# Replanning the static engine orders of a macaron transformer kernel with other stage costs and priorities

## What was changed

It edits the planner's numbers only. No instruction of any stage is edited, and the dependences are the same; what differs in the program is the order of the stages on PE, ACT, DVE, POOL and SP, the banks that results take, and the waits that follow from those. The costs of the SP stages go up while the delay behind SP goes down; some costs of compute stages are moved; and nearly every bias has another value, with `TURN_TABLE` at 3.5 instead of 3.

```diff
-DELAY = {"PE": 200, "ACT": 210, "DVE": 130, "POOL": 70, "SP": 2400}
+DELAY = {"PE": 200, "ACT": 210, "DVE": 130, "POOL": 70, "SP": 1900}
...
-            add("load_y", s, g, "SP", 100, [old], age)
+            add("load_y", s, g, "SP", 700, [old], age)
...
-        add("i_stats", s, g, "DVE", 1040, source, age)
+        add("i_stats", s, g, "DVE", 1300, source, age)
...
-        add("hi", s, m, "ACT", 370, [("xT", s, m)], age)
-        add("lo", s, m, "DVE", 480, [("hi", s, m)], age)
+        add("hi", s, m, "ACT", 590, [("xT", s, m)], age)
+        add("lo", s, m, "DVE", 640, [("hi", s, m)], age)
...
-        add("v_shift", s, m, "SP", 150, [("v_out", s, m), lane("mix", lane2)], age)
+        add("v_shift", s, m, "SP", 1100 if m % TILES else 550, [("v_out", s, m), lane("mix", lane2)], age)
...
-        add("scores", s, m, "PE", 1250, [("qT", s, m), ("kT", s, m), ring_p], age, ["s0", "s1"])
+        add("scores", s, m, "PE", 1260, [("qT", s, m), ("kT", s, m), ring_p], age, ["s0", "s1"])
...
-        add("mix", s, m, "PE", 1350, [("pT1", s, m), ("v_shift", s, m), of("wo", two)], age, ["oT"])
-        add("oT", s, m, OT_ENGINE, 600, [("mix", s, m)], age)
-        add("wo", s, m, "PE", 910, [("oT", s, m)], age, ["y"])
+        add("mix", s, m, "PE", 1130, [("pT1", s, m), ("v_shift", s, m), of("wo", two)], age, ["oT"])
+        add("oT", s, m, OT_ENGINE, 490, [("mix", s, m)], age)
+        add("wo", s, m, "PE", 895, [("oT", s, m)], age, ["y"])
...
-        add("ff_shift", s, f, "SP", 300, [("attend", s, m + i) for i in range(GROUP)] + [over], age)
-        add("ff_stats", s, f, "DVE", 1040, [("ff_shift", s, f), ("ff_norm", *FF[n - 2]) if n >= 2 else None], age)
+        add("ff_shift", s, f, "SP", 3100, [("attend", s, m + i) for i in range(GROUP)] + [over], age)
+        add("ff_stats", s, f, "DVE", 1300, [("ff_shift", s, f), ("ff_norm", *FF[n - 2]) if n >= 2 else None], age)
...
-            add(f"hid{c}", s, f, "DVE", 680, [(f"gelu{c}", s, f), turns["hid"]], age)
+            add(f"hid{c}", s, f, "DVE", 665, [(f"gelu{c}", s, f), turns["hid"]], age)
...
-TURN_TABLE = 3
-BIAS = {"add_k": 1.5, "add_q": 2.5, "attend": -3.75, "down": 3.5, "exp0": 1.5, "exp1": 0.5, "ffT": -1.5,
...
+TURN_TABLE = 3.5
+BIAS = {"add_k": 1.25, "add_q": 2.75, "attend": -4.25, "down": 4, "exp0": 2.25, "exp1": 2, "ffT": 0.5, "ff_add": 3,
...
```

More of the change, by code:

```diff
@@ L241, in feed_forward @@
                 old = ("store", s, f - PASS // GROUP) if r else None
-                add("load_x", s, f, "SP", 100, [old], age - 8)
+                add("load_x", s, f, "SP", 700, [old], age - 8)
                 add("pass_out", s, f, "DVE", 620, [("ff_add", s, f), ("load_x", s, f)], age)
@@ L246, in feed_forward @@
                 add("pass_out", s, f, "DVE", 620, [("ff_add", s, f)], age)
-                add("store", s, f, "SP", 100, [("pass_out", s, f)], age)
+                add("store", s, f, "SP", 700, [("pass_out", s, f)], age)
     def global_group(self, s, g, f, age):
@@ L254, in global_group @@
         used = ("g_v", *G_GROUPS[n - 1]) if n else None
-        add("g_stats", s, g, "DVE", 1040, [("pass_out", s, f), ("g_norm", *G_GROUPS[n - 2]) if n >= 2 else None], age)
+        add("g_stats", s, g, "DVE", 1300, [("pass_out", s, f), ("g_norm", *G_GROUPS[n - 2]) if n >= 2 else None], age)
         add("g_rstd", s, g, "POOL", 1400, [("g_stats", s, g)], age)
@@ new lines @@
+BIAS = {"add_k": 1.25, "add_q": 2.75, "attend": -4.25, "down": 4, "exp0": 2.25, "exp1": 2, "ffT": 0.5, "ff_add": 3,
+        "ff_norm": 3, "ff_rstd": 3.75, "ff_shift": 4.25, "ff_stats": 0.5, "g_T": -2.25, "g_add": -4.5, "g_exp": -4,
+        "g_k": 0.5, "g_k_out": -4, "g_max": -3.75, "g_mix": -0.25, "g_norm": 1.75, "g_pT": 2.25, "g_q": -1.5,
+        "g_q_out": 2, "g_rstd": -5, "g_scores": 1.25, "g_stats": 0.75, "g_tp": 4.5, "g_v": 4, "g_v_out": -3.75,
+        "gelu0": -5.25, "gelu1": 6, "gelu2": -4.75, "hi": 3.75, "hid0": 4.75, "hid1": -0.5, "hid2": 2.25,
+        "i_norm": -5, "i_rstd": -2, "i_stats": 1.5, "inv": 3.25, "inv_out": -3.25, "inv_sum": -5, "k": 4.5,
+        "kT": 5.25, "lo": -0.5, "load_y": -0.75, "max0": -2.25, "max1": 2.75, "mix": 2, "nT": -2.75, "nT_lo": -5,
+        "oT": -3, "pT0": -4, "pT1": 3, "pass_out": -0.75, "q": 5.25, "qT": 3.25, "rope_q": 0.5, "roped": -0.5,
+        "scale": 3.25, "scores": -1.75, "sq_k": 0.75, "sq_q": 1.75, "store": -3.25, "sums": -1.25, "tk": -0.5,
+        "tp0": 1.75, "tp1": 1.5, "tq": -2.75, "up0": -1.25, "up1": -6, "up2": -4.25, "v": 5.5, "v_out": 2.75,
+        "v_shift": -0.75, "wo": -2.5, "xT": -2.75}
```

## What the kernel has to compute

```python
# x: (4 sequences, 1024 tokens, 128 features)
def _layer(x, ...):                       # 8 heads of 64, windows of 64 keys, look back one window
    h = shift_token(x)                    # second half of the features comes from the token before
    q, k, v = split(h @ wqkv)             # 128 -> 3 * 512
    q = l2norm(q) * qs; k = l2norm(k) * ksc
    q, k = rotary_xpos(q, k)
    x = x + local_attention(q, k, v) @ wo
    h = layernorm(shift_token(x)) * lg + lb
    a, g = split(h @ w1 + b1)             # 128 -> 2 * 341
    return x + (a * gelu(g)) @ w2 + b2

def ffn(x): return _layer(_layer(x, layer 0), layer 1)

x = x + 0.5 * ffn(_layernorm(x))
x = x + causal_attention(_layernorm(x), W_qkv)    # one head of 128, all 1024 keys
x = x + 0.5 * ffn(_layernorm(x))
```

## Where the time went without the edit

| what | before |
|---|---|
| median of 3 executions | 1530.45 us (1528.89 to 1534.82) |
| the profiled execution: its own time, span | 1533.16 us, 1531.4 us |
| granted TensorE clock, mean | 0.978 |
| PE (matmuls) busy | 1369.2 us, 89% |
| PEld (weight loads, beside PE) busy | 1119.7 us, 73% |
| DVE (VectorE) busy | 1249.3 us, 82% |
| ACT (ScalarE) busy | 1227.3 us, 80% |
| POOL (GpSimd) busy | 1043.3 us, 68% |
| chain that ended last, by engine | PE 31%, DVE 26%, ACT 20%, POOL 9%, issue 6%, SPq 4%, DMA 4% |

### Profiler output for the unedited kernel

One profiled execution on the slowest core, in us unless ns is written; L12 is line 12 of the kernel. 1 busy time (PEld: TensorE's weight loads), 2 busy tenths in 40 slices (PEclk: granted clock), 3 DMA queues, 4 the chain that ended last, 5 costly groups with the idle time before them and its releaser, 6 DMA issues.

```text
span 1531.4 us, 41083 instructions
## 1 busy us (share of the span) xinstructions
PE 1369.2 (89%) x15240; PEld 1119.7 (73%) x15240; DVE 1249.3 (82%) x2664; ACT 1227.3 (80%) x3896; POOL 1043.3 (68%) x768
## 2 busy tenths in 40 slices
PE   2798899999999999899989898999989999998985
PEld 2587777777877777777777776877777777777864
DVE  5887888879887988789778788978997888878682
ACT  2789888877887788788877888887778878998873
POOL 2887688846654777687766778765667558868471
PEclk9999999999999999999999999999999999999998
DMA  5111101101010101112111121100111111111111
GB/s 186 29 36 26 43 22 29 33 22 25 23 30 22 35 22 36 49 30 56 37 29 39 26 57 29 36 19 22 29 25 29 22 29 29 40 32 26 36 29 28
DMA packets 68594, 53.78 MB, mean 35 GB/s; under 512 B 39216, under 2 KB 51888, under 8 KB 68400
## 3 DMA queue, kind: packets, MB, share of 16 engines
q1 hardware_dynamic: 67536, 50.05, 13.7%
q10 hardware_dynamic: 864, 1.12, 0.2%
HBM read 9.20 MB, written 2.10 MB: 7 GB/s over the span
## 4 chain that ended last, share of the span: by engine, by line
PE 31%; DVE 26%; ACT 20%; POOL 9%; issue 6%; SPq 4%; DMA 4%; POOLq 0%; DVEq 0%; ACTq 0%
ACT probs L875 7%; PE bank L763 4%; POOL inv_norm L1146 3%; DMA shifted<-y 3%; DVE norm L1024 3%; DVE rope_a L1032 3%; PE bank L687 3%; DVE rope_a L1017 3%; DVE rope_b L1019 3%; PE bank L737 3%; PE bank L728 2%; POOL rope_a L1138 2%; PE bank L706 2%; DVE neg_max L1038 2%; ACT pT L882 2%
## 5 line engine op out<-in xcount | busy, mean ns | idle before, releaser
L875 ACT ACTIVATE probs<-bank,neg_max 128x128 f32<-128x128 f32 x1024 | 365.8, 387 | 40.2 <-DVE neg_max L1038 38.5
L1138 POOL TENSOR_TENSOR rope_a<-rope_a,rope_b 128x512 f32<-128x512 f32 x256 | 326.0, 1280 | 100.9 <-DVE rope_b L1019 100.8
L1146 POOL TENSOR_TENSOR inv_norm<-norm,minus_half 128x16 f32<-128x16 f32 x128 | 375.6, 2935 | 10.7
L1152 POOL TENSOR_TENSOR probs<-probs,inv_sum 128x1024 f32<-128x1024 f32 x128 | 243.8, 1905 | 178.4 <-DVE inv_sum L1044 178.3
L875 ACT ACTIVATION_READ_ACCUMULATOR probs<-bank,neg_max 128x1 f32 x1024 | 231.5, 226 | 0.0
L1017 DVE TENSOR_TENSOR rope_a<-bank,cos_t 128x512 f32<-128x512 f32 x256 | 174.1, 680 | 29.7 <-ACT squares L845 28.6
L679 PE MATMUL bank<-wqkv_lo,hT_hi 128*128 128x512 f32 x384 | 182.4, 475 | 13.2 <-DVE rope_b L1019 4.1
L1038 DVE TENSOR_REDUCE neg_max<-bank 128x4 f32<-128x512 f32 x256 | 169.8, 681 | 15.6 <-PE bank L706 14.2
L687 PE MATMUL bank<-ident,rope_a 128*128 128x128 f32 x1024 | 149.8, 283 | 28.2 <-DVE rope_a L1032 26.3
L1032 DVE TENSOR_TENSOR rope_a<-rope_a,bank 128x1024 f32<-128x1024 f32 x128 | 154.9, 1210 | 24.6 <-POOL rope_a L1138 13.2
L1019 DVE TENSOR_TENSOR rope_b<-bank,sin_t 128x512 f32<-128x512 f32 x256 | 174.2, 680 | 0.0
(11 more groups left out here) (123 smaller groups left out, 2958.9 us busy)
## 6 DMA issues: line engine op xcount, KB each, us to landing
v_even<-v_odd SPq DMA_DIRECT2D x240, 128.0 KB, 2.3
shifted<-y SPq DMA_DIRECT2D x32, 128.0 KB
shifted<-y SPq DMA_DIRECT2D x32, 112.0 KB
y<-in_x SPq DMA_DIRECT2D x8, 256.0 KB, 5.8
x<-in_x SPq DMA_DIRECT2D x8, 256.0 KB, 5.4
out_x<-x SPq DMA_DIRECT2D x8, 256.0 KB, 3.1
probs<-in_wqkv SPq DMA_DIRECT2D x1, 768.0 KB, 6.5
pT<-in_wqkv SPq DMA_DIRECT2D x1, 768.0 KB, 8.1
```

The source lines that it names most:

```text
L875: ins = act.activation(probs[:, shared_slot("local", s, m), i, :], b[:, c * P:(c + 1) * P], ACT.Exp, bias=neg_max[:, k % RING, i:i + 1], s ...
L1138: pool.tensor_tensor(rope_a[:, k % RING, cols], rope_a[:, k % RING, cols], rope_b[:, cols], ALU.add).then_inc((added_q, added_k)[j], 1)
L1146: pool.tensor_tensor(inv_norm[:, k % RING, :], norm2[:, k % RING, :], minus_half[:, :], ALU.pow).then_inc(inv_norm_ready, 1)
L1152: pool.tensor_tensor(probs[:, slot, :, :], probs[:, slot, :, :], inv, ALU.mult).then_inc(probs_ready, 1)
```

## Forecast, written ahead of the run

The prediction took TensorE to bound the kernel, with about 80 us of holes in the steady work. From 1530.5 us it took 12 for the shift's wait and 2.5 for other costs, added 4 for new waits: 1520 us, range 1503 to 1537.

## On the chip

The kernel needs nearly the same time, 0.45% less.

| | before | after |
|---|---|---|
| median of the executions timed together | 1531.73 us (1528.89 to 1535.34, 8 runs) | 1525.36 us (1522.35 to 1526.20, 8 runs) |
| ratio | | 0.9955, 95% interval 0.9941 to 0.9968 |
| the profiled execution: its own time, span | 1533.16 us, 1531.4 us | 1522.35 us, 1520.6 us |
| PE busy | 1369.2 us | 1363.9 us |
| DVE busy; span less busy | 1249.3 us; 282.1 us | 1252.4 us; 268.2 us |

The change makes the kernel 6.4 us faster by the medians; the ratio, 0.9955, puts it at 0.45% or 6.9 us. The profiled executions differ by 10.8 us, since the one of after is the fastest of its eight; so differences between two single profiles are good to a few microseconds only.

What follows compares the result with a forecast made beforehand.

Steps and rivals of the forecast that it cites:

- faster by over 0.5%: Whole kernel: the outcome class given the highest chance, 0.57.
- the middle class: Whole kernel: a time within 0.5% of the kernel before, given a chance of 0.25.
- the mechanism: VectorE's list: statistics placed too early for the shift's DMA; corrected SP costs put other work there, removing most of 37.7 us.
- TensorE's wait for the normalised rows: On TensorE, behind VectorE's stand for the shift's DMA: 26.0 us of waiting in the kernel before.
- a third of the wait reaches the end: VectorE's 37.7 us wait for the shift: since VectorE has slack, about 12 us reaches TensorE and the end.
- 4 us for the new waits of the fresh biases: All engines' lists: a fresh set of biases reshuffles all waits, and new ones add 4 us.
- every instruction stay: On TensorE: busy time stays about 1369 us; only the holes, the start and the drain can move.
- new in-order waits as the way to the slower side: Between ScalarE, GpSimd and TensorE: more holes than the shift gave back, about 1539 us; slower by over 0.5% had 0.18.
- costs and biases as separate terms: In the sum: 2.5 us off for the other costs and 4 us added for fresh biases, each counted by itself.
- the smaller cost corrections: Split, mix and output copy: costs move by 0.1 to 0.2 us each, small changes of order, 2 to 3 us.

## Looking back

### Why the prediction was right in its total and wrong in two terms

The prediction was 1520 us, within 1503 to 1537, with faster by over 0.5% as the likeliest outcome (0.57). Measured were 1525.36 us, 0.45% under the kernel before, so just inside the middle class, which had 0.25; the interval of the ratio, 0.9941 to 0.9968, reaches over the edge of that class at 0.995.

**The main cause of the measured outcome.** The planner had counted the feed-forward shift on SP too short (2.7 us for a transfer of over 4), and so VectorE, whose list is fixed, stood waiting for its DMA for 37.7 us. The replanned lists put other work there and left 4.4 us. That wait was worth about its full length: with the lists of before untouched and the statistics reading unshifted rows, which need no transfer (a kernel that leaves the right statistics out and only prices the wait), it took 1497.47 us against 1534.87, 37.4 us less. The new lists lost most of that again. With the wait out of both kernels, the new lists took 1521.23 us and the old ones 1497.47: some 26 us more (23.8 by the medians, 28 by the ratios to the kernel before). The two together, 33.3 us of wait removed and some 26 us given back, leave about 7 us of gain; 6.4 us were measured. That this closes is no separate proof: by the ratios, the 38 us of the wait, the 28 us given back and 3 us for what was left of the wait are steps that lead from the kernel before to the changed one, and such steps add up to its 7 us whatever their causes.

**Right: the mechanism.** It was read from the waits and the chain that the plan put the statistics too early, and that the new SP costs would move them. The wait went from 30 pieces to 2. Of TensorE's wait for the normalised rows, which the prediction set behind it, only 7.0 of 26.0 us went; it fell no further (20.0 us) in the kernel with the old lists and the wait out, so most of it had other causes.

**Wrong: a third of the wait reaches the end.** The prediction took 12 us of the 37.7, because VectorE had slack: it was busy 82% of the span. The whole wait measured 37.4 us, three times the forecast. The busy share was no measure of slack: the engine runs its list in order, so a wait at one entry holds up every later one, and the engines whose lists are interleaved with this one stand in turn. The Trainium skill says the same of the queue ("PSUM — Partial Sum Buffer", section "Engine vs sequencer instructions": "ScalarE/VectorE/GpSimdE queues are strict FIFO"); by that, nothing later in the queue fills a stalled entry's time, and the price of 37.4 us for 37.7 us of waiting agrees with it. With the wait out, TensorE's weight loads waited 28.2 us instead of 39.5 for VectorE's rotated rows, and ScalarE's softmax 25.9 instead of 38.5 for its row maxima. A part that the prediction had no term for is TensorE's clock. In the profiled executions 9.1 of the 33.2 us saved were shorter matmuls, at a mean granted clock of 0.986 against 0.978. At one such wait of the kernel before, the clock is seen to fall to its lower level, 1.2 GHz, while TensorE stood 3.36 us for the normalised rows, and to stay there for some 6 us. Whether the wait explains all of that clock was not shown.

**Wrong: 4 us for the new waits of the fresh biases.** It measured about 26 us, as the difference of new and old lists with the wait out of both. From the kernel before to the changed one, the rows of VectorE that grew are the wait of the residual adds for TensorE, from 51.6 to 64.9 us, of the gated product for ScalarE, 15.8 to 29.4, and of the row maxima for TensorE, 14.2 to 22.3. Some 8 of the 26 us are again longer matmuls at a lower granted clock (PE busy 1368.0 against 1360.1 us), and six more table loads of 1.283 us, where the prediction had every instruction stay, are a part of unknown weight. The forecast named new in-order waits as the way to the slower side, so the kind of loss was seen and its size was not. The two errors, some 21 us too little gain (33.3 us removed, 12 counted) and 22 us too little loss, nearly cancelled. The total was near by luck.

**Wrong in kind: costs and biases as separate terms.** The prediction took 2.5 us for the smaller cost corrections by themselves; no run isolates them. With all new costs and the old biases the kernel took 1579.16 us, 46 us more than before, although the wait for the shift was down to 8.3 us; with the new biases and the old costs it took 1617.81 us, 84 us more. Neither half is a gain alone, so such a term cannot be added up.

**A trap on the way.** Moving the statistics one stage later in the old lists cut the wait by 22.5 us and the time by only 2.7 us. Read alone, this says that the wait was slack, and the kernel with the wait out and its order untouched says that it was not. The move also made the statistics later, and other waits grew: that for the copied norms from 9.5 to 13.6 us, that for the reciprocal deviations from 2.2 to 6.7. In the new lists the same move, with no wait to gain, cost some 8 us (1.0009 against 0.9955 of the kernel before). That is less than the 20 us that are missing here; what the move costs in the old lists was not measured. Two stages earlier in the new lists cost 44 us, and 11 us when the wait was out of both kernels, so about 33 of the 44 came with the returned wait.

**What stays open.** Which of the changed biases make the new waits was not tried. Part of the 37.4 us may be that the statistics no longer hang on the shift, so that the chain behind them is shorter, beside the wait itself; the edit takes both together. In the new lists, where 4.4 us of the wait were left, the same edit gave only 3 to 4 us, so there a shorter chain was worth no more than that. How much of the clock's share hangs on the wait was not tried either.

### What to carry to other kernels

Where engines run fixed lists that are tightly interleaved, as here, start from the full length when you price a wait on one of them, even if that engine is busy 82% of the time; its idle share is no proof of slack. Read TensorE's granted clock on both sides as well, since part of the price can stand there. To learn what a wait is worth, take away what causes it and leave every order alone; a reordering that hides it moves other things too, and here gave 2.7 us for 22.5 us of wait hidden, where all 37.7 were worth 37.4. When a plan's costs are corrected and its priorities fitted anew, compare old and new lists once with the corrected wait out of both: here that showed that the old lists were some 26 us better but for one DMA wait, so a way to remove that wait at its source, if one exists that keeps the result, would be worth more than planning around it.

### What the runs showed that was not expected

- The full price of the shift's wait: 37.7 us of waiting, of which 2.9 stayed, and 37.4 us of time.
- The clock went with the waits. The two lists with the wait for the shift (37.7 and 27.7 us of it) had PE busy 1369.2 and 1379.4 us; with the wait out of them, 1360.1 and 1363.1 us for the same matmuls.
- How sharp a fitted list is: in the new lists, one place later for 31 entries of VectorE's list cost some 8 us, two places earlier 44 us (11 without the wait), and half of the planner's numbers without the other half 46 and 84 us.
- The number of table loads, 1283 ns each, follows from the planner's numbers: 83 with the old ones, 89 with all the new ones, 103 with the new biases alone and 113 with the new costs alone.
